# GpSimd's weight subtraction in six pieces, and two turns of layer 2's maxima at a later place in the order

**Profiler page.** The page is one execution under the profiler, slowest core; times in us unless marked ns, Lnnn a source line. Parts: engine busy times, 40 slices in busy tenths (PEclk is TensorE's granted clock), DMA queues, the critical chain, the costliest instruction groups (busy, mean ns, idle before and its releaser), DMA issues.

```text
span 356.0 us, 6738 instructions; the slowest of 8 cores (346.7 to 356.0 us)
## 1 busy us (share of the span) xinstructions
PE 311.5 (88%) x2532; PEld 235.4 (66%) x2532; DVE 213.9 (60%) x447; ACT 164.7 (46%) x316; POOL 116.8 (33%) x211
## 2 busy tenths in 40 slices
PE   0679989899979799898989999989789899898996
PEld 0569879779868787676778888656454344443355
DVE  3844574766558337436665986678757668675023
ACT  2325465446543305335443664324126566576770
POOL 4245530435538234452646533434320000000000
PEclk9989669687876659989999999999999989999998
DMA  6974758551675410343444359950009300000001
GB/s 176 292 186 88 146 110 201 112 103 42 126 176 124 78 41 4 83 112 97 68 118 118 89 164 173 232 163 0 0 8 196 84 0 3 3 0 2 0 2 59
DMA packets 58353, 33.61 MB, mean 94 GB/s; under 512 B 40149, under 2 KB 52058, under 8 KB 57938
## 3 DMA queue, kind: packets, MB, share of 16 engines
q1 hardware_dynamic: 55954, 29.49, 35.5%
q10 hardware_dynamic: 2304, 3.67, 4.6%
q0 software_dynamic: 64, 0.03, 0.1%
HBM read 25.06 MB, written 8.17 MB: 93 GB/s over the span
## 4 chain that ended last, share of the span: by engine, by line
PE 69%; DVE 13%; ACT 7%; issue 5%; DMA 3%; ACTq 2%; POOL 1%; POOLq 0%; DVEq 0%
PE PS L1105 37%; PE PS L1319 6%; PE PS L1277 5%; PE PS L1301 4%; PE PS L1190 4%; PE PS L1163 2%; DVE piece L711 2%; ACTq L995 2%; DVE nmp L883 2%; PE PS L1201 2%; DMA scr_c<-piece 2%; DMA piece<-scr_c 2%; PE PS L1286 1%; DVE piece L823 1%; PE PS L1109 1%
## 5 line engine op out<-in xcount | busy, mean ns | idle before, releaser
L1105 PE MATMUL PS<-xb,piece 128*128 128x512 f32 (+1 forms) x336 | 82.8, 398 | 9.3 <-DVE piece L855 7.2
L1105 PEld LDWEIGHTS PS<-xb,piece 128*128 128x128 f32 x336 | 61.9, 217 | 22.3 <-issue 6.6
L883 DVE TENSOR_REDUCE nmp<-PS 128x1 f32<-128x512 f32 (+1 forms) x96 | 53.5, 596 | 28.8 <-PE PS L1280 26.9
L1076 ACT ACTIVATE piece<-PS 128x1024 f32<-128x1024 f32 (+3 forms) x64 | 42.6, 706 | 18.4 <-PE PS L1304 9.9
L1105 PE MATMUL PS<-piece,piece 128*128 128x512 f32 (+1 forms) x216 | 47.7, 367 | 0.0
L698 POOL TENSOR_TENSOR piece<-piece,piece 128x512 fp32r<-128x512 f32 x20 | 28.8, 1439 | 42.1 <-ACT piece L1042 42.1
L1105 PEld LDWEIGHTS PS<-piece,piece 128*128 128x128 f32 x216 | 36.5, 204 | 5.2 <-issue 0.3
L1301 PE MATMUL PS<-piece,piece 103*128 103x512 bf16 (+3 forms) x128 | 30.1, 311 | 1.7 <-ACT piece L1048 0.9
L1277 PE MATMUL PS<-piece,piece 103*128 103x512 bf16 (+1 forms) x96 | 31.0, 352 | 0.0
L694 POOL TENSOR_TENSOR piece<-piece,piece 128x512 f32<-128x512 f32 x16 | 21.3, 1331 | 26.0 <-DVE piece L858 26.0
L812 DVE TENSOR_REDUCE nm<-PS 128x4 f32<-128x512 f32 x32 | 19.9, 684 | 16.0 <-PE PS L1163 16.0
(11 more groups left out here) (158 smaller groups left out, 525.2 us busy)
## 6 DMA issues: line engine op xcount, KB each, us to landing
piece<-in_w_gate SPq DMA_DIRECT2D x10, 256.0 KB, 3.0
piece<-in_w_up SPq DMA_DIRECT2D x10, 256.0 KB, 4.0
piece<-in_w_down SPq DMA_DIRECT2D x10, 256.0 KB, 4.7
scr_qk<-piece SPq DMA_DIRECT2D x8, 256.0 KB, 2.9
piece<-scr_qk SPq DMA_DIRECT2D x32, 64.0 KB, 2.7
piece<-scr_v SPq DMA_DIRECT2D x8, 256.0 KB, 3.1
piece<-scr_cmb ACTq DMA_DIRECT2D x8, 256.0 KB, 4.0
scr_c<-piece ACTq DMA_DIRECT2D x32, 48.0 KB
```

What stands on the lines that cost most here:

```text
L883: V.tensor_reduce(nmp[:, hh, i, part:part + 1], PS[:, BANK[event], 0:a_width(i, part)], AX.X, ALU.max).then_inc(s["a_maxed"], 1)
L1076: A.activation(PT[n % 2][:, 2 * p:2 * p + 2, 0:w], PS[:, 2 * p:2 * p + 2, 0:w], ACT.Exp, scale=SCALE).then_inc(s["p_ready"], 1)
L1105: last = M.matmul(to, left(a, k), right(z, k), start=start and n == 0, stop=stop and n + 1 == len(passes))
```

**Timings so far.**

- time, median of 3 runs: 355.92 us (355.72 to 356.80)
- profiled execution: time, span of its slowest core: 357.72 us, 356.0 us (core 7; cores 346.7 to 356.0)
- busy: TensorE, VectorE, ScalarE, GpSimd: 311.5 us (88%), 213.9 (60%), 164.7 (46%), 116.8 (33%)
- chain of waits, by engine: TensorE 69%, VectorE 13%, ScalarE 7%, issue 5%, DMA 3%
- mean granted TensorE clock of core 7: 0.899

**Task.**

```python
xn = layernorm(x)
x = x + attention0(xn) + tree_ffn(xn)      # 16 heads of 16, full softmax; soft tree of 255 nodes, 256 leaves
xn = layernorm(x)
x = x + attention1(xn) + experts(xn)       # 16 heads of 16, causal softmax; 8 routed experts (top 2) and a shared one

def attention1(x):
    K, Q, V = split(x @ W_kqv + b_kqv)                   # to heads
    a = softmax(where(causal, -inf, Q @ K.T) / sqrt(16))
    return (a @ V) @ W_o + b_o

def experts(x):
    c = top-2 of softmax(x @ router_w), else 0
    return shared(x) + sum over e of c[e] * ((silu(x @ gate[e]) * (x @ up[e])) @ down[e])
```

**Modification.** GpSimd's one subtraction of 128 x 1536 for each of the first three experts becomes six instructions of 128 x 256, with the semaphore on the last. The third and fourth turn of a group's maxima (NT 2 and 3) no longer follow directly on their split (N) but stand behind the second and the fourth of the next group's first scores (A); for the last group they stand at the end of the list of maxima, with empty places ahead of each. The lead of the list that is merged into BESIDE grows from 8 to 10 events. `spread` holds back the transposition of the router's weights (routeT) while a group of four wide events is being laid down.

```diff
 def spread(main, other):
-    merged, k = [], 0
+    merged, held, k = [], [], 0
     for i, item in enumerate(main):
         merged += [item] * (item is not None)
         upto = len(other) * (i + 1) // len(main)
-        merged += other[k:upto]
+        split = item is not None and item[0] in ("max0", "exp0") and item[2] % WIDE < WIDE - 1
+        merged += [e for e in other[k:upto] if not (split and e[0] == "routeT")]
+        held += [e for e in other[k:upto] if split and e[0] == "routeT"]
+        if not split:
+            merged, held = merged + held, []
         k = upto
     return merged
...
 def find_max(g):
...
-    return order + [("NT", g, 2), ("NT", g, 3)]
-LEAD = 8
+        if hh == 0 and k in (1, 3) and g > 0:
+            order.append(("NT", g - 1, 2 + k // 3))
+    return order
+LEAD = 10
...
 def attention_order():
...
     per_group, at = len(maxima) // (NG - 1), LEAD
+    maxima += [None] * 2 + [("NT", LASTG, 2), None, None, ("NT", LASTG, 3)]
...
         for m in range(4):
-            to += found[cut[m]:cut[m + 1]] + main[m:m + 1]
+            to += [e for e in found[cut[m]:cut[m + 1]] if e] + main[m:m + 1]
...
                 elif kind == "WL" and n < WW:
                     pool.wait_ge(s["ehigh_done"], n + 1)
-                    G.tensor_tensor(ww[n % WW][:, 1, :, :], raw[n % 2], ww[n % WW][:, 0, :, :].bitcast(F32),
-                                    ALU.subtract).then_inc(s["elow_done"], 1)
+                    for k in range(KD):
+                        for o in range(0, 3 * FF, FF):
+                            high = ww[n % WW][:, 0, k, o:o + FF].bitcast(F32)
+                            last = G.tensor_tensor(ww[n % WW][:, 1, k, o:o + FF], raw[n % 2][:, k, o:o + FF], high, ALU.subtract)
+                    last.then_inc(s["elow_done"], 1)
```

**Outcome.** The edit cost 0.53% of the run time.

Over 22 runs each the kernel takes 356.9 us (median; before 355.6), a ratio of 1.0053 with a 95% interval of 1.0030 to 1.0076: slower by half a per cent. 347 us, faster by 2.5%, was forecast. So totals go by the ratios. The stages are read from these single executions, each as the median over the eight cores of the core's own stage, and they needn't add up to the ratio.

What follows compares the result with a forecast made beforehand. It took layer 1's chain through VectorE's division and TensorE's layer 2 waits for the split as limits: 5.8 plus 6.6 us, 12.4 in full (343.5 us). About seven tenths was expected: 347 us, range 342.5 to 353.

Steps and rivals of the forecast that it cites:

- GpSimd's pieces: Layer 1: VectorE's context division gets in between subtraction pieces, lasting at most about 1.35 us; 5.8 us saved on the chain.
- the turned maxima: Layer 2: TensorE's four waits for VectorE's split, 6.6 us together, nearly all go because other needed work lies between.
- seven tenths: Share of the full 12.4 us expected to be realised, since the next wait stands close behind; gives 347 us.
- Nothing is added: Whole kernel: same matmuls in another order, turned rows needed only some steps later; no cost counted.
- the third division's: Layer 1, third context division: 2.2 us saved, with TensorE's own wait ahead of the output projection as the limit.
- the denser TensorE's clock: One of the next waits named as standing close behind, the reason for expecting only about seven tenths; no separate size.
- The strongest way to the other side: VectorE waits for the sixth piece, up to 2 us longer per subtraction; bank waits return; about 358 us; slower 0.06.

**Why the prediction was wrong.**

The prediction added up two gains, 5.8 us from GpSimd's pieces and 6.6 us from the turned maxima, took seven tenths of them and said that the change adds nothing, "the same matmuls come in another order". The measured time is 0.5% longer (ratio 1.0053, 1.0030 to 1.0076).

**The step that failed: "Nothing is added".** The main cause of the result is a side effect of the new order. Taking two turns out of the first group's list shortens it from 120 to 118 events, and because the experts' 118 events are laid among it by proportion, nearly all of them move forward by one or two places. With this shift alone in the kernel before, the time rose to 368.13 us (ratio 1.0366); with the old places in the changed kernel it fell to 346.45 us (ratio 0.9739). I had read the merge as the frame of the change and hadn't seen that the list's length is one of its arguments. The stage from the last first-layer scores to the end of the experts went from 137.1 to 144.2 us, +7.1, and to 135.3 with the old places; TensorE's waits for VectorE's gating of the expert halves in it went from 6.5 to 13.6 us.

With the shift undone, the two gains together are worth 2.6% (1.9 to 3.3), which is what the forecast's seven tenths had asked for, though split otherwise. So the sum of the two gains held, and the term put at nothing is what failed.

**How the shift costs.** The loop that sets this stage is: gate matmuls, tanh, VectorE's gating, next gate matmuls in the same bank. The gating could start early, but VectorE takes its events in list order. After the shift, four of the late gatings stand right behind a maximum whose scores TensorE computes only after an expert's output matmuls, and a fifth behind a split of the keys. With those five neighbours swapped and nothing else, the gap from the fourteenth expert half to the last fell from 45.9 to 39.5 us (before the change 41.4). That order binds VectorE this way is also what the Trainium skill says ("Perfetto Trace Analysis", section "Tensor Engine Instruction (MATMUL, LD_WEIGHTS)": ACT, DVE and GPSIMD "are strict FIFO"); the trace agrees, with VectorE idle for 1.24 us in front of the maximum while the gating behind it held up TensorE for 0.93 us.

In the early half the changed kernel lost 2.3 us over expert halves 0 to 6 and 1.4 over 6 to 13; the old places took back 2.8 and 1.3. What in that half does it I read from the traces alone. TensorE's longest wait there, with the tanh of the sixth half on ScalarE, the subtraction ahead of the gating and the gating itself (L865), in the changed kernel from 154 to 168 us:

```profile
157.76 0.62 ACT L1047 ACTIVATE piece<-PS 128x512 f32<-128x512 f32 x1
...
161.38 0.42 DVE L721 TENSOR_TENSOR piece<-PS,piece 128x256 fp32r<-128x256 f32 x1 [1.35 <-ACT piece L1018]
...
162.70 0.67 DVE L865 SCALAR_TENSOR_TENSOR piece<-piece,PS 128x512 f32<-128x512 f32 x1
...
163.52 4.38 PE L1115 MATMUL PS<-xb,piece 128*128 128x512 f32 x12 [3.32 <-DVE piece L865]
```

and the same instructions in the kernel before, 158.5 to 171 us:

```profile
164.99 0.59 ACT L1037 ACTIVATE piece<-PS 128x512 f32<-128x512 f32 x1
...
165.87 0.42 DVE L711 TENSOR_TENSOR piece<-PS,piece 128x256 fp32r<-128x256 f32 x1 [1.32 <-ACT piece L1008]
...
166.61 0.68 DVE L855 SCALAR_TENSOR_TENSOR piece<-piece,PS 128x512 f32<-128x512 f32 x1
...
167.44 1.62 PE L1105 MATMUL PS<-xb,piece 128*128 128x512 f32 x6 [1.67 <-DVE piece L855]
```

The wait for the sixth gating doubled, and the matmuls behind it ran slower (4.38 us for 12 against 1.62 for 6). The granted clock was 0.66 from 163.5 to 168 us behind the longer stand, a mix of the two levels of 1.2 and 2.4 GHz, and 1.00 from 167.4 to 171 us before. List order seems to bind here too: the sixth gating begins 4.3 us after its tanh has ended on all eight cores of the changed kernel, and 1.0 us after on all eight of the kernel before and of the changed kernel with the old places. In between, VectorE does the division and the subtractions that stand ahead of the gating in its list and that wait for ScalarE; that the tanh now stands earlier in ScalarE's list doesn't help. But order isn't all of it, as two of the eight cores (0 and 5) lost nothing over halves 0 to 6 (37.9 us). Which swap in the list makes that wait longer wasn't tried, so for the early half the shift is shown as the cause, and how it costs there stays open.

**GpSimd's pieces: the mechanism was right, the size too large.** I expected VectorE's division of the context, which took 3.62, 2.30 and 3.69 us beside the long subtraction, to fall to at most 1.35 us and 5.8 us to leave the chain. It fell to 0.87, 0.42 and 0.91 us, and the first stage became 5.1 us shorter by the cores' medians. From the fifth tile's maximum scores on, TensorE's idle time fell from 6.7 to 3.4 us there, and its busy time from 44.9 to 42.9 us at a mean granted clock of 0.82 instead of 0.76. The pieces alone, though, shortened that stage by 3.0 us (one execution; in the four kernels that have pieces and moved turns it ended at 118.7 to 121.1 us) and were worth only 0.7% of the whole (0.3 to 1.1%, about 2.4 us). The term that was too large is the third division's, 2.2 us: by the medians of the cores TensorE's wait ahead of the output projection there only fell from 2.8 to 2.3 us (behind the second division from 2.3 to 0.7). The next wait stood close behind, as on the profiled core, where VectorE stands 3.07 us for the context's transfer ahead of the third division, against 0.25 us before. The Trainium skill ("SBUF — State Buffer", section "SBUF: two separate sides") calls the ports that VectorE and GpSimd share "an exclusive lock", held for a whole instruction against a VectorE operation with two SBUF inputs; the trace agrees, for the division with two inputs waited out the subtraction while the reciprocal with one took 0.95 us beside it.

**The turned maxima: right, with three quarters of the waits gone.** I expected four waits of 6.6 us together to go almost wholly. Three of 1.8 us together are left. At 284.68 us, for one, TensorE still stands 0.47 us ahead of the turns: the work that now lies between doesn't quite cover the split. The stage of layer 2's attention became 4.7 us shorter (79.1 to 74.4 us), but this isn't the same sum: 1.5 us of the waits that went stood in the stage ahead of it. In the attention stage TensorE's idle time fell from 8.2 to 5.2 us, and its busy time from 70.8 to 68.9 us. There the granted clock was below its upper level for part of the stage on every core before (on core 7 it was 0.58 from 282.9 to 287.0 us, right behind a wait of 1.70 us for the split), and 1.00 throughout on every core after. The forecast had named the denser TensorE's clock among the things that would take gain back; in both places it rose. No run has the moved turns alone. With the old places, the kernel with both gains lies 1.9% (6.8 us) under the one with the pieces alone; by the two intervals it can be 0.8 to 3.0%.

**The strongest way to the other side, as I put it,** was that VectorE isn't let in before the sixth piece and that the moved turns' gain comes back as waits for a bank, about 358 us. That the time came close to this is luck. VectorE was let in, and the moved turns kept their gain; the waits that grew are for a bank, but for the experts' bank, behind a gating that the shift had moved.

**What to carry to other kernels.**

Where a program lays one list among another by proportion, removing or adding an event anywhere changes the neighbours of all the others: print both merged lists and compare them before adding up what the moved event is worth. When a change helps where it was meant to and the total doesn't move, cut the span into stages at fixed events on all cores, and look for the stage that nobody meant to touch. On an engine that works in list order, put the event that the next loop turn waits for ahead of a neighbour whose inputs come later; here five such swaps took 6.4 us off the late expert halves on six of eight cores.

**What the runs showed of the hardware that was not expected.**

A GpSimd subtraction of 128 x 256 takes 0.74 us (median of 18) where a sixth of the long one is 0.58; six pieces take 4.3 to 4.6 us against 3.45. VectorE got in between pieces that follow each other without any wait: on the profiled core its division took 0.87 and 0.91 us when it came while they ran, against 0.43 alone. Over all eight cores 24 divisions ran beside pieces, the longest 0.97 us; beside the long subtraction they took up to 3.69 us. In the attention stage, shorter waits of TensorE came with a higher granted clock: 0.978 by the cores' median before, 1.00 after. And a shift of one or two places with no change to any instruction moved the time by 3.7%, more than either intended change was worth.
